# A token tile on ScalarE's DMA queue, and the mask seed built earlier, in an attention and expert kernel

**Trace summary.** The page is one execution under the profiler, slowest core; times in us unless marked ns, Lnnn a source line. Parts: engine busy times, 40 slices in busy tenths (PEclk is TensorE's granted clock), DMA queues, the critical chain, the costliest instruction groups (busy, mean ns, idle before and its releaser), DMA issues.

```text
span 177.5 us, 3314 instructions; the slowest of 8 cores (176.6 to 177.5 us)
## 1 busy us (share of the span) xinstructions
PE 172.1 (97%) x1148; PEld 156.3 (88%) x1148; DVE 137.5 (77%) x272; ACT 111.3 (63%) x252; POOL 115.6 (65%) x83
## 2 busy tenths in 40 slices
PE   7999999999999999999999999999999999999991
PEld 7889889898999898989898989898999999887881
DVE  1658974938988878896988788888888888877764
ACT  2253569339766958687748784778558665759700
POOL 3358987915987495949591959286946876425460
PEclk9999999999999999999999999999999999999998
DMA  4799999541525444452536162608030213000003
GB/s 116 245 328 282 346 281 354 227 144 39 132 108 163 132 126 116 125 171 66 170 114 186 33 209 66 227 5 209 33 118 0 55 66 93 25 2 4 0 0 120
DMA packets 7809, 23.23 MB, mean 131 GB/s; under 512 B 880, under 2 KB 1520, under 8 KB 7792
## 3 DMA queue, kind: packets, MB, share of 16 engines
q1 hardware_dynamic: 7792, 23.01, 42.1%
HBM read 22.49 MB, written 0.52 MB: 130 GB/s over the span
## 4 chain that ended last, share of the span: by engine, by line
PE 85%; DMA 6%; DVE 4%; SPq 1%; POOLq 1%; POOL 1%; issue 1%; DVEq 0%
PE y_ps L617 23%; PE q_ps L410 23%; PE pv_ps L590 9%; PE s_ps L559 6%; DMA tab<-tables 6%; PE pv_ps L410 6%; PE s_ps L548 5%; PE y_ps L460 4%; PE s_ps L550 4%; PE y_ps L473 2%; PE s_ps L544 1%; DVE rot_q L890 1%; POOLq L91 1%; POOL spare L393 1%; DVE spare L1035 1%
## 5 line engine op out<-in xcount | busy, mean ns | idle before, releaser
L295 POOL TENSOR_TENSOR wq_lo<-raw_q,wq_hi 128x1024 fp32r<-128x1024 f32 x15 | 36.0, 2398 | 36.2 <-ACT wq_hi L686 36.2
L295 POOL TENSOR_TENSOR wo_lo<-raw_o,wo_hi 128x1024 fp32r<-128x1024 f32 x16 | 38.4, 2401 | 11.8 <-ACT wo_hi L686 11.8
L730 ACT ACTIVATE s_ps<-s_ps,minus_max 128x128 f32<-128x128 f32 x64 | 25.2, 393 | 18.9 <-DVE minus_max L929 18.7
L410 PE MATMUL q_ps<-xT_hi,wq_hi 128*128 128x256 f32 x120 | 30.9, 289 | 0.0
L410 PE MATMUL q_ps<-xT_lo,wq_hi 128*128 128x256 f32 x120 | 30.0, 282 | 0.0
L890 DVE TENSOR_TENSOR rot_q<-q_ps,tab 64x512 f32<-64x512 f32 x30 | 20.7, 688 | 11.9 <-PE q_ps L410 11.6
L617 PE MATMUL y_ps<-wo_hi,attn_hi 128*128 128x512 f32 x60 | 24.0, 400 | 0.0
L617 PE MATMUL y_ps<-wo_hi,attn_lo 128*128 128x512 f32 x60 | 23.8, 397 | 0.0
L617 PE MATMUL y_ps<-wo_lo,attn_hi 128*128 128x512 f32 x60 | 23.8, 396 | 0.0
L410 PEld LDWEIGHTS q_ps<-xT_hi,wq_hi 128*128 128x128 f32 x120 | 22.7, 189 | 0.1
L410 PEld LDWEIGHTS q_ps<-xT_lo,wq_hi 128*128 128x128 f32 x120 | 22.6, 189 | 0.1
(11 more groups left out here) (169 smaller groups left out, 429.4 us busy)
## 6 DMA issues: line engine op xcount, KB each, us to landing
raw_q<-w_q SPq DMA_DIRECT2D x16, 512.0 KB, 4.2
raw_o<-w_o SPq DMA_DIRECT2D x16, 512.0 KB, 4.7
raw_k<-w_k SPq DMA_DIRECT2D x8, 256.0 KB, 5.2
raw_v<-w_v SPq DMA_DIRECT2D x2, 512.0 KB, 10.7
spare<-w_v SPq DMA_DIRECT2D x2, 512.0 KB, 11.6
x_sb<-x SPq DMA_DIRECT2D x2, 256.0 KB, 3.4
out<-spare SPq DMA_DIRECT2D x4, 128.0 KB, 1.8
tab<-tables SPq DMA_DIRECT2D x1, 320.0 KB, 9.8
```

The lines of the kernel that those rows point to most:

```text
L295: nc.gpsimd.tensor_tensor(dst, src, hi.bitcast(F32), ALU.subtract).then_inc(done, 1)
L410: yield i, lambda: nc.tensor.matmul(dst, parts[w][:, c, :], xs[:, c, :], start=(i == 0), stop=(i == len(passes) - 1))
L730: a = nc.scalar.activation(s, s, ACT.Exp, bias=minus_max[:, t % 2, rows, h:h + 1], accum_out=row_sum[:, t % 2, rows, h:h + 1])
```

**Old kernel.**

| | before |
|---|---|
| time, median of 3 runs (lowest to highest) | 179.32 us (178.91 to 179.68) |
| the profiled execution's own time | 179.23 us |
| its span, slowest core (all cores) | 177.5 us (176.6 to 177.5) |
| granted TensorE clock, by core | 0.996 to 1.000 |
| busy: PE, PEld, DVE, ACT, POOL | 97%, 88%, 77%, 63%, 65% |
| DMA: moved, mean rate | 23.23 MB, 131 GB/s |
| chain of waits, by engine | PE 85%, DMA 6%, DVE 4%, others 5% |

**Computes.**

```python
def reference(x, wq, wk, wv, wo, router_w, A, B):      # x: 8 x 256 x 512, float32
    xn = layernorm(x)                                  # over 512, eps 1e-5
    # attention: 32 query heads, 8 key/value heads, head size 128
    q, k, v = heads(xn @ wq.T), heads(xn @ wk.T), heads(xn @ wv.T)
    q, k = rope(q), rope(k)
    s = q @ repeat(k).T / sqrt(128)
    s = s * where(qpos >= 107, key_scale, 1) + causal  # key_scale: 0.5, 1.5 or 1 by key position
    attn = softmax(s) @ repeat(v) @ wo.T
    # experts: 4 of rank 16, the top 2 by the router, softmax of their logits as gates
    gates = softmax(top2(xn @ router_w.T))
    delta = sum_e gates_e * (xn @ A_e.T @ B_e.T)
    return x + attn * silu(delta)
```

**Change tried.** ScalarE issues the load of the second token tile on its own DMA queue as its first instruction in the program; SyncE no longer issues it. On GpSimd the three instructions that build `seed` stand ahead of the two powers of the statistics instead of behind the low part of the first key weights, and one wait of GpSimd on itself (`lower_done`) is gone.

```diff
             # SyncE
-            for t in range(TILES):
-                sp.dma_start(x_sb[:, t, :], x[P * t:P * (t + 1), :]).then_inc(x_in[t], 16)
+            sp.dma_start(x_sb[:, 0, :], x[0:P, :]).then_inc(x_in[0], 16)
             load("k", 0)
             load("q", 0)
             load("q", 1)
...
             # GpSimd
-            pool.wait_ge(lower_done, 1)
-            pool.wait_ge(half_done, 1)
-            for t in range(TILES):
-
-                pool.wait_ge(eps_done, t + 1)
-                nc.gpsimd.tensor_tensor(rstd[:, t:t + 1], meanvar[:, t, 1:2], minus_half[:, :], ALU.pow).then_inc(rstd_done, 1)
-            low_part("k", 0)
             nc.gpsimd.memset(seed[:, 0:P], 0.0).then_inc(seed_done, 1)
             for m in range(2):
                 nc.gpsimd.affine_select(seed[:, P * (m + 1):P * (m + 2)], zeros[:, :], [[-1, P]], ALU.is_ge, MASKED, base=0,
                                         channel_multiplier=1).then_inc(seed_done, 1)
+            pool.wait_ge(half_done, 1)
+            for t in range(TILES):
+
+                pool.wait_ge(eps_done, t + 1)
+                nc.gpsimd.tensor_tensor(rstd[:, t:t + 1], meanvar[:, t, 1:2], minus_half[:, :], ALU.pow).then_inc(rstd_done, 1)
+            low_part("k", 0)
             pool.wait_ge(wq_lo_done, 1)
             low_part("q", 1)
...
             # ScalarE
+            act.dma_start(x_sb[:, 1, :], x[P:SEQ, :]).then_inc(x_in[1], 16)
             tokens_high(0)
             tokens_high(1)
             high_part("q", 0)
```

More of the change, by code:

```diff
@@ L358, in _ @@
                                     channel_multiplier=0).then_inc(lower_done, 1)
-            pool.wait_ge(lower_done, 1)
+            nc.gpsimd.memset(seed[:, 0:P], 0.0).then_inc(seed_done, 1)
+            for m in range(2):
+                nc.gpsimd.affine_select(seed[:, P * (m + 1):P * (m + 2)], zeros[:, :], [[-1, P]], ALU.is_ge, MASKED, base=0,
+                                        channel_multiplier=1).then_inc(seed_done, 1)
             pool.wait_ge(half_done, 1)
@@ L365, in _ @@
             low_part("k", 0)
[L366 to L369, removed]
             pool.wait_ge(wq_lo_done, 1)
```

**Predicted.** TensorE was taken as the limit (97% busy), waiting for transfers in the first 19 us. Of 0.43 us from earlier issues, 0.3 to 0.4 us was counted: 179.32 - 0.35 = 178.97 us; predicted 178.95 us, between 178.1 and 179.8.

**Outcome.** The edit cost 1.8% of the run time.

| | before | after |
|---|---|---|
| time, median (lowest to highest) | 179.20 us (178.91 to 179.68) | 182.44 us (182.00 to 183.57) |
| ratio to before, 95% interval | | 1.0185 [1.0162, 1.0208] |
| profiled execution: own time, span of the slowest core | 179.23 us, 177.5 us | 182.49 us, 180.8 us |

The kernel became 1.85% slower, 3.2 us by the medians; a gain of 0.35 us was forecast. All ratios leave out executions in which some cores ran at a clock of 0.95 or less and the time was near 200 us (among them one of five with the weights held back and three of five with both tiles on ScalarE's queue).

The account below looks back on a forecast made before the run.

Parts of the forecast that it names:

- SyncE's later issues come 0.43 us earlier: SyncE's queue at the start: one issue fewer ahead of the weights, half of 0.86 us, brings every later issue 0.43 us earlier.
- The second tile's wait can go; the weights must land earlier too: Early statistics: their 0.30 us wait can go, but the first key weights' cast waited 0.51 us, so earlier tokens alone gain nothing.
- The hole in the transfers at 4 to 5 us: Transfer engines, busy 0.11 of the time from 4 to 5 us, were said to have some room for earlier weights.
- a gain of 0.9 us: Strongest way to more: two queues fill the hole at 4 to 5 us, winning about 0.9 us, 178.4 us.
- The slower case (180.1 us): ScalarE's issue behind its table load: second tile lands 1.3 us later, 0.51 us hidden, time 179.32 + 0.8 = 180.1 us.
- The mask seed built earlier on GpSimd is worth nothing: GpSimd: the seed moves from a 1.82 us idle stretch to one waiting for the statistics, worth nothing.

**Why the prediction was wrong.**

The prediction was a gain of 0.35 us, from SyncE's issues coming 0.43 us earlier; measured was a loss of 3.2 us (179.2 to 182.4 us).

**Main cause.** With the second token tile on ScalarE's DMA queue, the transfer engines serve both queues in turn. The two token tiles then land together, within 0.3 us of each other on every core, where before they came one after the other. On four of the eight cores that did no harm (both tiles there by 4.8 us). On the other four, with the weights in flight behind the tiles, single engines fell behind: the last of 16 engines reported the first tile only at 6.2 to 6.9 us, where it was at most 4.15 us in the profile before. The first statistics, the transposes and all that follows start that much later, and the first scores of the slowest core moved from 18.6 to 21.9 us. The runs that show it: with the queue change alone the kernel took 1.0186 times as long as before (whole change: 1.0185); with SyncE's weights held back until both tiles were there, the two queues brought both tiles by 5.2 us on all cores; with both tiles on ScalarE's queue, so that weights were served beside them from the start, the second tile landed at 8.5 us or later on every core and the kernel took 1.033 times as long as before.

**The clock adds to it.** On the two slowest cores TensorE idled 3.38 and 3.70 us for the tokens, and its granted clock then stood at 0.50 (1.2 GHz) for some 3 us. Two other cores had the same late tokens, idled 2.81 and 3.19 us and kept their clock. From the landing of the first tile to the first scores it was 14.9 us on the two cores with the fall and 13.4 us on the two without, so the fall cost 1.5 us. Spans were 180.3 and 180.8 us with late tokens and the fall, 178.6 and 178.9 us with late tokens alone and about 176.9 us with early tokens. So of the 3.7 us between the first group and the last, about 1.5 us are the clock and the other 2.2 us the late tokens. Idle time alone does not tell when the clock falls: it fell after 2.76 us on one core of the run with the queue change alone, and after 1.85 us on one core with a single queue and the weights held back. With 24 instead of 14 filler matmuls (on zeros, to keep TensorE busy until the tokens come) the loss fell from 1.85% to 1.16%, and the clock stayed up on all cores of that profile; there the filler itself holds up the cores whose tokens are early.

Point by point:

- **SyncE's later issues come 0.43 us earlier: right.** The first key weights were issued at 1.22 us instead of 1.71 us. The Trainium skill's page "DMA: Bandwidth & Descriptors", section "Issuing engines are not separate DMA queues", says that issuing from several engines saves only the issuing time, since all run on the same engines and interleave; the trace agrees, with 0.49 us saved there.
- **"The second tile's wait can go; the weights must land earlier too": half right, and the price of it missed.** On four cores the second tile did land early, at 4.15 to 4.79 us, and these cores' spans (176.6 to 177.2 us) are at the good end of those before (176.6 to 177.5 us). This is the step that failed: a transfer moved to another queue was taken to save its place in the first queue and nothing else. That the first tile, whose own issue was not touched, could lose by it, was put at nothing; it landed 2.4 to 3.0 us later on the other four cores, and TensorE's clock, which the forecast does not mention, added 1.5 us on two of them.
- **The hole in the transfers at 4 to 5 us** was read as room, and filling it as the way to a gain of 0.9 us. It was filled (from 0.11 to 1.02 of the time), but partly with weights: on the slowest core the first packets of query weights start at 4.70 us, the last of the token tiles at 6.23 us. The hole was also read on one core: of the cores before, others were 0.47 to 1.22 busy in that stretch.
- **The slower case (180.1 us) was named with a wrong mechanism.** It let ScalarE's issue of the tile stand behind its table load. The issue came first, at 0.79 us, the load at 1.22 us. The delay of the tile was larger than that case allowed for, and fell on both tiles.
- **The mask seed built earlier on GpSimd is worth nothing: right.** Moving it alone gave 1.0003 [0.9973, 1.0033] times the time before.
- **One core for eight.** The forecast was worked out on the slowest core of the profile. The time is that of the slowest of eight, so a delay that strikes four of them, not always the same four, struck all four executions (182.0 us or more).

Left open: why the four late cores get their first packet 0.4 to 0.7 us later than the others, and why on just those cores single engines then fall up to 2.5 us behind. The weights in flight are shown to be needed for landings after 6 us. They were held on all cores at once, so a core's own weights and those of the other core of its pair are not told apart, and which of memory and engine holds the packets was not tried. With the weights held the second queue still brought the first tile later (by 5.0 us, with one queue by 3.7 us). What that costs is open: with the hold, one queue gave 1.011 and two gave 1.013 times the time before, their intervals overlap, and in both the weights were issued only when the second tile was there, at nearly the same time.

**What to carry to other kernels.**

In this kernel the first-needed transfer was protected by its place at the head of the only busy queue; a second queue beside it gave that up, for both transfers, to save under half a microsecond of issuing. Before such a move ask what will be in flight beside it on each queue, look at the last engine's landing and not the typical one, and look at all cores. A wait of some 3 us early in the kernel also cost TensorE its clock on two of four cores, 1.5 us on top of 2.2 us.

**What the runs showed of the hardware.**

In these runs two queues shared by pieces and not by bytes. With both tiles on ScalarE's queue and all weights on SyncE's, on core 1 the first tile (256 KB) landed at 4.38 us and the first key weights (256 KB), first on SyncE's queue, at 4.19 us. The second tile (256 KB) landed at 8.65 us and the query weights behind the keys (512 KB) at 8.43 us. A tile has 128 rows of 2 KB, a unit of query weights 128 rows of 4 KB: the same number of pieces, and they end together (within 0.2 to 0.6 us on all cores). The page "DMA: Bandwidth & Descriptors" of the Trainium skill, section "Queues, rings and completion order", says that each engine takes turns between its queues, a whole packet at a time, typically of 9 to 17 descriptors. The trace agrees on the turns, and shows shorter ones than a tile's eight pieces on an engine: the first reports of the two tiles came 0.16 to 0.27 us apart with two queues, and 0.66 to 1.08 us apart with one.

A transfer's landing has a long tail. On core 0 of the changed kernel the 16 engines reported the first tile between 3.93 and 6.52 us, eight of them by 4.34 us. Of the second tile's 2 KB pieces, whose median is 0.08 us, the longest took 1.0 to 1.5 us on each of the four late cores, and 0.1 to 0.8 us on the others; with the weights held back it took 0.6 us or less on every core. Before the change pieces of up to 1.6 us were there too, but none was the first tile's: all those over 1 us ended after it had landed.
